# Alternating the logits blocks between the halves of the PE rows, and moving one subtraction from VectorE to GpSimd

### What does this kernel compute?

```python
q = (x @ Wq).reshape(b, n, N_HEADS, HEAD_DIM)
k, v = jnp.split(ctx @ Wkv, 2, axis=-1)
...
q = apply_axial_rope(q, pos_map)
k = apply_axial_rope(k, ctx_pos_map)
logits = jnp.einsum('bqhd,bkhd->bhqk', q, k) * scale
w = jax.nn.softmax(logits, axis=-1)
attn = jnp.einsum('bhqk,bkhd->bqhd', w, v)
attn = attn.reshape(b, n, N_HEADS * HEAD_DIM)
return attn @ Wout + bout
...
x = x + jnp.tanh(g_xattn[0]) * attention(layernorm(x))
x = x + jnp.tanh(g_ffn[0]) * experts(layernorm(x))
```

### Which lines change?

The blocks of eight heads are cut in another way. Before, blocks 0 and 1 lay in the head groups 0 and 1 (PE rows 0 to 63) and blocks 2 and 3 in the groups 2 and 3 (rows 64 to 127). Afterwards blocks 0 and 2 lie in the lower rows and blocks 1 and 3 in the upper ones, and each block takes every second unit. The layout of the maxima, their DMA, the order of the heads in `attend` and the order of the outputs in `divide` follow. Separately, ScalarE copies the transposed attention output a second time, at full precision, into a new SBUF tile (ATF), and GpSimd subtracts the high half from it, behind its bias addition. VectorE's subtraction, which read PSUM, stays for the last batch alone.

```diff
--- before.py
+++ after.py
@@ -150,6 +150,7 @@
         YS = sb("YS", [P, D])
         ATH = sb("ATH", [P, DK * P], F32R)
         ATL = sb("ATL", [P, DK * P], F32R)
+        ATF = sb("ATF", [P, DK * P])
         ST2 = sb("ST2", [P, 6])
         MV2 = sb("MV2", [P, 2])
         NW2 = sb("NW2", [P, 2])
@@ -217,7 +218,7 @@
         o_sb = sem("o_sb")
         oT_ps, sums_inv, attn, aT_ps = sem("oT_ps"), sem("sums_inv"), sem("attn"), sem("aT_ps")
         y_sb = sem("y_sb")
-        a_hi, a_lo, proj_ps, x1_done = sem("a_hi"), sem("a_lo"), sem("proj_ps"), sem("x1_done")
+        a_hi, a_full, a_lo, proj_ps, x1_done = sem("a_hi"), sem("a_full"), sem("a_lo"), sem("proj_ps"), sem("x1_done")
         stats2, var2, eps2, rstd2 = sem("stats2"), sem("var2"), sem("eps2"), sem("rstd2")
         h2_ready, h2T_ps, h2_hi, h2_lo = sem("h2_ready"), sem("h2T_ps"), sem("h2_hi"), sem("h2_lo")
         rt_ps, rt_sb, rtT_ps, rtT_sb = sem("rt_ps"), sem("rt_sb"), sem("rtT_ps"), sem("rtT_sb")
@@ -321,7 +322,7 @@
             def spread_max(b, half):
 
                 sp.wait_ge(mT_sb, 2 * b + half + 1)
-                sp.dma_start(QT[ROWS * (2 * half + 1) - 1:ROWS * (2 * half + 2):ROWS, (b // 2) % 2, :, toks(b)],
+                sp.dma_start(QT[ROWS - 1:P:ROWS, (b // 2) % 2, half:UNITS:2, toks(b)],
                              MT[:, half, :]).then_inc(m_dma[half], 16)
 
             def load_low_rank():
@@ -421,6 +422,12 @@
                 pool.wait_ge(y_sb, b + 1)
                 pool.wait_ge(xb_done, b + 1)
                 nc.gpsimd.tensor_tensor(X[:, b, :], X[:, b, :], YS[:], ALU.add).then_inc(x1_done, 1)
+
+            def a_low(b):
+
+                pool.wait_ge(a_hi, b + 1)
+                pool.wait_ge(a_full, b + 1)
+                nc.gpsimd.tensor_tensor(ATL[:], ATF[:], ATH[:].bitcast(F32), ALU.subtract).then_inc(a_lo, 1)
 
             def rstd1_of(part):
 
@@ -539,6 +546,8 @@
                     norm2(i - 2)
                 if live(i):
                     add_bias(i)
+                if live(i - 1):
+                    a_low(i - 1)
                 if i == 1:
                     low16(pool, nc.gpsimd, 2, QR, Q16, q_hi, q_lo, q_dma)
                 if i % 2 == 0 and q_pair(i - 1) is not None:
@@ -724,6 +733,8 @@
                     act.wait_ge(proj_ps, b)
                     act.wait_ge(a_lo, b)
                 nc.scalar.activation(ATH[:], YBANK[:, 0:D], ACT.Copy).then_inc(a_hi, 1)
+                if b < B - 1:
+                    nc.scalar.activation(ATF[:], YBANK[:, 0:D], ACT.Copy).then_inc(a_full, 1)
 
             def gated(b):
                 act.wait_ge(proj_ps, b + 1)
@@ -1014,7 +1025,7 @@
             def row_max(b, k):
                 dve.wait_ge(p1_ps, BLOCKS * b + k + 1)
                 half, part = divmod(k, 2)
-                nc.vector.tensor_reduce(MX[:, b % 2, half, :, 4 * part:4 * (part + 1)],
+                nc.vector.tensor_reduce(MX[:, b % 2, half, part].rearrange("p (j u) -> p j u", j=2),
                                         LM.rearrange("p j (u n) -> p j u n", u=4), AX_X, ALU.max).then_inc(max_done, 1)
 
             def divide(b):
@@ -1026,9 +1037,11 @@
                 dve.wait_ge(sums_inv, b + 1)
                 if b:
                     dve.wait_ge(aT_ps, b)
-                nc.vector.tensor_tensor(AT[:].rearrange("p (n s c) -> p n s c", s=2, c=HD),
-                                        o[:, :, 0:16].rearrange("p n (s c) -> p n s c", s=2),
-                                        RSUM[:].unsqueeze(3).to_broadcast([P, HEADS // 2, 2, HD]),
+                nc.vector.tensor_tensor(AT[:].rearrange("p (n h s) -> p h n s", h=2, s=2 * HD).rearrange(
+                                            "p h n (s c) -> p h n s c", s=2),
+                                        o[:, :, 0:16].rearrange("p (h n) (s c) -> p h n s c", h=2, s=2),
+                                        RSUM[:].rearrange("p (h n) s -> p h n s", h=2).unsqueeze(4).to_broadcast(
+                                            [P, 2, HEADS // 4, 2, HD]),
                                         ALU.mult).then_inc(attn, 1)
 
             def a_low(b):
@@ -1104,8 +1117,6 @@
                     row_max(f, 3)
                 if final:
                     logits_evac(1)
-                if live(t):
-                    a_low(t)
                 if final:
                     logits_place(1)
                 if live(f + 1):
@@ -1375,10 +1386,10 @@
             def heads(b, k):
 
                 m = (b // 2) % 2
-                for u in range(4 * (k % 2), 4 * (k % 2) + 4):
+                for i in range(4):
                     for j in range(2):
-                        h = ROWS * (2 * (k // 2) + j)
-                        yield j, slice(P * (u % 4), P * (u % 4 + 1)), h, (m, u, toks(b))
+                        h = ROWS * (2 * (k % 2) + j)
+                        yield j, slice(P * i, P * (i + 1)), h, (m, 2 * i + k // 2, toks(b))
 
             def logits(b, k):
 
@@ -1433,7 +1444,7 @@
                 for s in range(2):
                     for c in range(4):
                         last = mm(OBANK[32 * c:32 * (c + 1), P * k:P * (k + 1)],
-                                  VA[:, b % 2, 4 * k + c, 32 * s:32 * (s + 1)],
+                                  VA[:, b % 2, 8 * (k % 2) + 2 * c + k // 2, 32 * s:32 * (s + 1)],
                                   E[:, k % 2, P * (4 * s + c):P * (4 * s + c + 1)],
                                   start=s == 0, stop=s == 1)
                 last.then_inc(av_ps, 1)
```

### Where does the old version spend its time?

How to read it: one execution, slowest core, us unless ns; L and a number is a source line. 1 busy time by engine, 2 the same in 40 slices (tenths; PEclk the granted TensorE clock), 3 DMA queues, 4 the chain that set the end, 5 groups by cost and what they waited for, 6 DMA issues and landing times.

```text
span 450.8 us, 11585 instructions
## 1 busy us (share of the span) xinstructions
PE 434.7 (96%) x4490; PEld 362.4 (80%) x4490; DVE 290.8 (65%) x550; ACT 221.2 (49%) x391; POOL 215.0 (48%) x245
## 2 busy tenths in 40 slices
PE   6979899999999999989999999999999999999996
PEld 6867668777777767769888898898888888988986
DVE  6879989999998753456565454464464454544644
ACT  4557788898898874834232222322322322323221
POOL 6285699898896562876360430420520550640000
PEclk9799999999999999999999999999999999999999
DMA  9524112112012200030010020010020000000022
GB/s 241 185 72 169 44 33 72 33 44 75 25 51 75 75 4 1 9 132 1 1 67 4 1 71 0 1 70 1 0 70 0 1 0 0 0 1 1 1 93 95
DMA packets 18454, 20.50 MB, mean 45 GB/s; under 512 B 5096, under 2 KB 17128, under 8 KB 18408
## 3 DMA queue, kind: packets, MB, share of 16 engines
q1 hardware_dynamic: 16344, 19.84, 13.2%
q10 hardware_dynamic: 2064, 0.02, 0.3%
HBM read 11.30 MB, written 2.10 MB: 30 GB/s over the span
## 4 chain that ended last, share of the span: by engine, by line
PE 77%; POOL 8%; DVE 7%; issue 4%; ACT 2%; DMA 2%; SPq 0%; DVEq 0%; POOLq 0%; ACTq 0%
PE PS L1307 62%; PE PS L1435 5%; DVE MX L1017 3%; PE PS L1393 2%; PE PS L1419 2%; PE PS L1446 1%; POOL WL L451 1%; POOL H L444 1%; PE PS L1452 1%; PE PS L1334 1%; DMA QK<-Q 1%; PE PS L1476 1%; POOL X L423 1%; DMA X<-in_x 1%; DVE SM L1009 1%
## 5 line engine op out<-in xcount | busy, mean ns | idle before, releaser
L1201 DVE TENSOR_TENSOR SM<-SM,PS 128x512 f32<-128x512 f32 x64 | 43.7, 686 | 108.8 <-PE PS L1307 62.9
L859 ACT ACTIVATE SM<-PS 128x512 f32<-128x512 f32 x64 | 38.1, 599 | 138.4 <-PE PS L1307 138.4
L1307 PE MATMUL PS<-H2H,WH 128*128 128x512 f32 x256 | 100.5, 393 | 0.0
L1307 PE MATMUL PS<-H2L,WH 128*128 128x512 f32 x256 | 100.0, 391 | 0.0
L1307 PE MATMUL PS<-H2H,WL 128*128 128x512 f32 x256 | 99.8, 390 | 0.0
L1017 DVE TENSOR_REDUCE MX<-PS 128x8 f16<-128x1024 f32 x64 | 78.0, 1219 | 10.3 <-PE PS L1393 10.2
L712 ACT ACTIVATE E<-PS 128x1024 f32<-128x1024 f32 x64 | 65.4, 1022 | 13.8 <-PE PS L1419 12.4
L1307 PE MATMUL PS<-WL,MH 128*128 128x256 f32 x256 | 71.6, 280 | 0.0
L1307 PE MATMUL PS<-WH,MH 128*128 128x256 f32 x256 | 71.6, 280 | 0.0
L1307 PE MATMUL PS<-WH,ML 128*128 128x256 f32 x256 | 71.4, 279 | 0.0
L469 POOL TENSOR_SCALAR WH<-WS 128x512 fp32r<-128x512 f32 x18 | 26.8, 1492 | 70.3 <-PE PS L1307 69.7
(11 more groups left out here) (178 smaller groups left out, 707.5 us busy)
## 6 DMA issues: line engine op xcount, KB each, us to landing
WS<-in_Wexp SPq DMA_DIRECT2D x8, 768.0 KB, 4.3
QK<-K SPq DMA_DIRECT2D x24, 128.0 KB, 2.1
QK<-Q SPq DMA_DIRECT2D x24, 128.0 KB, 2.1
out<-X SPq DMA_DIRECT2D x8, 256.0 KB, 2.2
X<-in_x SPq DMA_DIRECT2D x3, 512.0 KB, 5.8
CTX<-in_ctxT SPq DMA_DIRECT2D x1, 768.0 KB, 6.9
X<-in_x SPq DMA_DIRECT2D x2, 256.0 KB, 4.0
QK<-MT SPq DMA_DIRECT2D x32, 4.0 KB
```

Of the source, the lines that this page charges most:

```text
L859: nc.scalar.activation(SIL[:, c, :], PS[:, c, :], ACT.Silu).then_inc(silu_done, 1)
L1201: nc.vector.tensor_tensor(MID[:, c, :], SIL[:, c, :], PS[:, 2 + c, :], ALU.mult).then_inc(m_done, 1)
L1307: last = mm(dst, s, m, start=n == 0, stop=n == len(ops) - 1)
```

### How fast was the old version?

| | before |
|---|---|
| time, median of 3 runs | 453.76 us (452.25 to 453.77) |
| the profiled execution: its own time, span | 452.58 us, 450.8 us |
| PE busy over the span | 434.7 us (96%) |
| VectorE (DVE) | 290.8 us (65%) |
| ScalarE (ACT) | 221.2 us (49%) |
| GpSimd (POOL) | 215.0 us (48%) |
| 100 to 140 us, in the attention: PE, DVE, ACT, POOL | 39.25, 37.03, 33.79, 34.77 us of 40 |
| 190 to 450 us, the experts: PE, DVE, ACT, POOL | 255.87, 138.04, 76.54, 78.47 us of 260 |

### What was predicted before the run?

The prediction took a closed loop, GpSimd to PE to ScalarE to GpSimd, as the bound; 2.5 us for steps with rotations and 1 us for later ones, summed as about +3 on 453.3, gave 456.3 us, range 451 to 460.

### Did it help?

New time over old: 1.0146, so slower.

| | before | after |
|---|---|---|
| time, median | 452.87 us (451.45 to 453.77) | 459.52 us (458.52 to 460.69) |
| ratio, with its 95% interval | | 1.0146 (1.0111 to 1.018) |
| the profiled execution: its own time, span | 452.58, 450.8 us | 459.56, 457.8 us |
| PE, DVE, ACT, POOL busy, 100 to 140 us | 39.25, 37.03, 33.79, 34.77 us | 36.91, 34.84, 33.16, 36.05 us |

The kernel became slower by 6.65 us, between the medians. In the attention PE and VectorE are less busy than before and GpSimd is busier.

A forecast was written before the change was run, and what follows sets the result against it.

The forecast's parts named there:

- The loop: Attention steps: closed loop from GpSimd to PE to ScalarE to GpSimd sets 17.7 us for two steps, +0.55 us.
- at best 0.45: Longer of two attention steps: residual could start at 124.05 against 124.49, so no loss and at best 0.45 us gained.
- How many steps lose: Attention steps with rotations: +0.55 us over some four and a half pairs, 2.5 us.
- The later steps: Attention steps without rotations: perhaps 0.3 us lost in each, 1 us together.
- The relief of PE and VectorE: Attention steps: 0.41 us removed on VectorE and part of 0.22 us for logits, 0.2 to 0.4 us off PE's path.
- the strongest other way: Loop has more slack; PE and VectorE save 0.3 to 0.4 us in each of 15 steps: 449 us; faster 0.24.
- The second copy on ScalarE: ScalarE, ahead of the last exponentials: an added ACT copy of about 0.3 us, an estimate.

### Why was the prediction right, and where its size came out short?

The main cause of the 6.65 us is the place of the moved subtraction in GpSimd's list. It stands behind the bias addition, and GpSimd's list, PE's projection and ScalarE's scaling form a closed loop from one residual addition to the next. Moved one place earlier, ahead of the bias addition, with the same work on every engine, it gave 452.56 us against 459.52 and 459.10 in the two sessions of the changed kernel. Of these 6.5 to 7.0 us the exchange of two instructions accounts for 4.66 between the first and the fifteenth residual addition (118.01 us against 122.67, at full clock in both from 60 us on); the rest lies ahead of them, where the changed kernel was granted half the clock for 6 us. Against the kernel before (116.94 us) the early place still cost 1.07 us, with the copy and the subtraction in it. One place later than in the change the kernel took 475.0 us.

- **The loop.** The prediction said that in the shorter of two steps the projection would start 1.0 us late and in the longer nothing would be lost, so that two steps take 17.7 us instead of 17.15. Measured: 9.12 us instead of 8.12, 8.61 instead of 9.03, 17.73 in all. This was right to a few hundredths, and the waits show how it works: between 60 and 180 us PE's matmuls waited 8.3 us for GpSimd's subtraction, in 8 waits of up to 1.6 us, where only one weight load had waited 0.2 us for VectorE's. The sum took for granted that the longer step would give back what it could, "at best 0.45". It gave 0.42; with the blocks of before it gave 0.29 (8.74 us), so the new block order has a part in it.
- **How many steps lose.** This is the term that was mis-sized. The prediction put +0.55 us on four and a half pairs, 2.5 us, for all steps with rotations. Those ten steps lost 4.45 us. Three pairs lost 0.56 to 0.59 us each, 1.73 us, as forecast. The first two steps lost 0.69 and 0.35 us, and the last two 0.99 and 0.69, since none of those four ended in the idle time of 1.64 us on GpSimd that let the longer step of a pair give 0.4 us back; theirs was 0.66 us at most. The first of them lost 0.69 us with the subtraction ahead of the bias addition as well: GpSimd was not idle before it in any of these kernels, so that loss is its added work and not the place. The loop had been read off one pair in the middle and multiplied; each step should have been compared with its own slack.
- **The later steps.** Four steps without rotations were given 1 us together; they lost 1.28.
- **The start.** The prediction had nothing there. In its profile the changed kernel was 1.25 us late before the first residual: from 27 to 33 us it was granted half the clock, 1.2 GHz, where the kernel before was granted the full one; that one had had its half rate earlier, from 10 to 15 us, and stood less far behind. Where the profile shows the full clock up to there (the subtraction ahead of the bias, or on VectorE from the second copy), the first residual came at 54.35 and 54.40 us, against 57.06 in the changed kernel and 55.81 before, so either lost time there. At full clock throughout the changed kernel took 456.56 us in one run against a median of 451.3, so by that run 5.2 us of the loss stand without any help of the clock; the profiles give 5.73 between the first and the fifteenth residual.
- **The relief of PE and VectorE.** The prediction took 0.2 to 0.4 us per step off PE's own path, and as the strongest other way let that decide the time, at 449 us. With the new block order alone the kernel took 450.89 us against 451.66, ratio 0.9959 (0.992 to 0.9997), 0.05 us for each of 15 steps. A first pair of blocks in opposite halves does take 0.35 us instead of 0.54, and the third 0.41 instead of 0.55, but the pairs behind them then wait for a row maximum on VectorE and take 0.68 instead of 0.56 and 0.59 instead of 0.46, so the time is not kept; these two of the four lay in opposite halves already. VectorE's relief of 0.41 us a step was not measured by itself. The kernel with all of the change and the subtraction ahead of the bias addition has it, and took 17.12 us for two steps, 16.55 of them GpSimd's work: no gain either, though there GpSimd leaves little room for one.
- **The second copy on ScalarE.** It was priced at 0.3 us a step, an estimate; it took 0.38 us. With the copy kept and the subtraction on VectorE the kernel took 451.81 us, level with before (ratio 0.999, 0.9958 to 1.0022). Against the new blocks alone it was 0.9 us slower, a difference that holds the copy and VectorE's slower subtraction together.

So the forecast direction and mechanism held, and +3 us was about half of what came. Its terms, 2.5 and 1, add up to 3.5, which it wrote as about 3. Between the two profiles, 7.0 us apart, 2.0 us were missed in counting the steps and 0.3 in the later ones, and 1.25 came with the clock of the start; the relief, which the sum counted only inside the loop, gave nothing on top. The measured 459.52 us lie 3.2 above the 456.3 forecast and 0.5 under the end of its range.

### What carries over to other kernels?

Before an instruction goes to another engine, follow the loop that it joins: from the instruction that waits for its result, through the engines behind, back to the head of the new engine's list, and place it as early in that list as its inputs allow. Here those were ready 1.8 us before its turn came. An engine that was 87% busy had room for 0.7 us more per step at a cost of some 1 us in all, but not at that place. And a loop's price is counted step by step: a step with slack gives back what a step without it loses.

### What did the runs show of the hardware?

- Matmuls on 32 rows each from opposite halves of the PE array interleave: eight of one block and eight of the other took 0.35 us together, against 0.54 one after the other in the same half. The second block must be ready when the first is issued: with its start 0.35 us behind, a pair in opposite halves took 0.68 us. The Trainium skill, "TensorEngine Tiling (Array Packing)", under "Restrictions and Gotchas", says that row tiles work side by side only into different PSUM banks; the blocks here write to banks 0, 1 and 2, 3, so the trace agrees as far as it goes; no run puts them into the same banks.
- VectorE and GpSimd hold each other up. In the kernel where VectorE subtracts from the second copy, both of its operands lie in SBUF, and it took 0.41 us beside GpSimd's normalization (one tensor operand) and 0.87 beside its bias addition (two); with one operand in PSUM, in the kernel before, it took 0.415 us on the mean of 16. The Trainium skill, "SBUF — State Buffer", under "SBUF: two separate sides", says that a VectorE instruction with two SBUF inputs and a GpSimd instruction that reads SBUF lock the same pair of ports and that the later one waits for the whole of the other. The trace agrees for the addition: VectorE's instruction ends 0.29 us after it, and GpSimd's next one takes 1.34 us instead of 1.16. The other way round, where VectorE was first by 0.10 us, it took 0.42 us and GpSimd's addition 0.91 instead of 0.73. The trace does not agree for the normalization, which held nothing up in five cases. Timeline of both engines in that kernel:

```profile
85.26 0.72 POOL L418 TENSOR_TENSOR X<-X,TGB 128x256 f32<-128x256 f32 x1
85.40 0.87 DVE L1049 TENSOR_TENSOR ATL<-ATF,ATH 128x256 fp32r<-128x256 f32 x1
...
85.95 1.34 POOL L390 TENSOR_TENSOR K<-SM,K 128x512 f16<-128x512 f32 x1
...
93.67 1.23 POOL L451 TENSOR_SCALAR H<-X,MV,NW 128x256 f32<-128x256 f32 x1
...
94.10 0.41 DVE L1049 TENSOR_TENSOR ATL<-ATF,ATH 128x256 fp32r<-128x256 f32 x1
...
136.50 0.42 DVE L1049 TENSOR_TENSOR ATL<-ATF,ATH 128x256 fp32r<-128x256 f32 x1 [0.28 <-ACT ATF L735]
136.60 0.91 POOL L418 TENSOR_TENSOR X<-X,TGB 128x256 f32<-128x256 f32 x1
```

- TensorE's clock was not granted alike from run to run. The kernel before, in 25 runs of one session, had mean granted clocks from 0.984 to 1.000 and times from 450.85 to 456.59 us, the lower clocks with the longer times. The Trainium skill, "TensorE: Matmul & The Clock Gate", Part 1, says that the number of slow matmuls at the start differs between runs of one kernel, and that with one or two busy cores on a die only half and full rate occur. The traces agree: the half rate fell between 10 and 15 us in the profile of the kernel before and between 27 and 33 us in that of the kernel after, and a window with a value between the two, such as 0.93, borders on one at half rate. PE in the kernel after (us, then busy us of PE, PEld, DVE, ACT and POOL with their instructions, clock, DMA share, GB/s):

```profile
24.00:27.00 3.00, 1.81 (x48) 1.41 (x48) 1.56 (x2) 1.12 (x2) 2.92 (x3) 0.93 0.01 2
27.00:30.00 3.00, 3.00 (x47) 2.25 (x43) 2.27 (x8) 0.81 (x3) 1.97 (x3) 0.50 0.02 5
30.00:33.00 3.00, 3.00 (x52) 2.10 (x51) 1.29 (x2) 1.63 (x4) 2.67 (x4) 0.50 0.39 130
33.00:36.00 3.00, 2.88 (x61) 2.22 (x57) 2.35 (x3) 2.57 (x6) 0.51 (x1) 0.93 0.40 134
```

  Whether the changed kernel meets this more often by itself stays open: it was at 0.992 or less in 9 of 10 runs, the kernel that subtracts before the bias in 2 of 10, and the two have the same instructions up to that place.
- A late loop can also take the clock. In the kernel with the subtraction one place later PE's matmuls waited up to 2.4 us per step, and between 60 and 180 us its clock was 0.87 to 0.91; the changed kernel, with waits of up to 1.6 us, kept 1.00 there. PE's windows of the former (us, busy, clock, DMA share, GB/s):

```profile
83.00:86.00 3.00, 1.15 (x22) 1.00 0.04 7
86.00:89.00 3.00, 3.00 (x53) 0.57 0.00 0
89.00:92.00 3.00, 3.00 (x58) 0.86 0.02 4
```
